# Quartered first loads, a later weight product and a new order of work around batch 2 in a gated attention and FFN kernel

**Profile.** How to read it: one execution, slowest core, us unless ns; L and a number is a source line. 1 busy time by engine, 2 the same in 40 slices (tenths; PEclk the granted TensorE clock), 3 DMA queues, 4 the chain that set the end, 5 groups by cost and what they waited for, 6 DMA issues and landing times.

```text
span 382.2 us, 6331 instructions
## 1 busy us (share of the span) xinstructions
PE 368.0 (96%) x2164; PEld 349.2 (91%) x2164; DVE 253.8 (66%) x701; ACT 169.0 (44%) x283; POOL 187.8 (49%) x119
## 2 busy tenths in 40 slices
PE   7998999687999999999999999999999999999996
PEld 7866889686999999999999999999899999998996
DVE  1388986996587865876678765876778765463601
ACT  1376766134654348244563347342572342043030
POOL 0065999458432694038541785137640682032511
PEclk9999999798999999999999999999999999999999
DMA  7999902046403164040812146030821210001102
GB/s 236 390 401 384 375 10 110 2 164 191 190 6 111 56 192 192 3 161 22 305 57 94 70 133 251 0 126 39 280 104 55 110 55 3 0 3 55 57 0 110
DMA packets 16704, 48.76 MB, mean 128 GB/s; under 512 B 2097, under 2 KB 6321, under 8 KB 16689
## 3 DMA queue, kind: packets, MB, share of 16 engines
q1 hardware_dynamic: 15952, 48.28, 34.9%
q10 hardware_dynamic: 736, 0.30, 0.3%
HBM read 40.18 MB, written 8.39 MB: 127 GB/s over the span
## 4 chain that ended last, share of the span: by engine, by line
PE 80%; POOL 9%; issue 3%; DVE 3%; DMA 2%; ACT 1%; SPq 0%; DVEq 0%; POOLq 0%
PE bank L1103 58%; PE bank L1113 8%; PE bank L1219 5%; POOL w_ext_lo L500 3%; PE bank L1133 3%; PE bank L1189 3%; DMA xd_first<-in_x_cols 2%; PE bank L1150 2%; POOL resid L488 1%; POOL cd_lo L471 1%; POOL b_up_lo L524 1%; PE bank L1159 1%; DVE xt_lo L913 1%; POOL x_rstd L460 1%; DVE x_stats L784 1%
## 5 line engine op out<-in xcount | busy, mean ns | idle before, releaser
L1103 PE MATMUL bank<-w_ext_hi,xt_hi 128*128 128x384 f32 (+1 forms) x384 | 133.2, 347 | 0.7 <-DVE xt_lo L913 0.7
L1103 PE MATMUL bank<-w_ext_lo,xt_hi 128*128 128x384 f32 (+1 forms) x384 | 130.4, 340 | 0.0
L1103 PE MATMUL bank<-w_ext_hi,xt_lo 128*128 128x384 f32 (+1 forms) x384 | 130.3, 339 | 0.0
L1103 PEld LDWEIGHTS bank<-w_ext_hi,xt_hi 128*128 128x128 f32 x384 | 73.5, 191 | 1.7 <-DVE xt_lo L913 0.9
L1103 PEld LDWEIGHTS bank<-w_ext_hi,xt_lo 128*128 128x128 f32 x384 | 73.1, 190 | 0.5 <-issue 0.2
L1103 PEld LDWEIGHTS bank<-w_ext_lo,xt_hi 128*128 128x128 f32 x384 | 72.9, 190 | 0.0
L494 POOL TENSOR_TENSOR fin<-fin,resid 128x1024 f32<-128x1024 f32 x15 | 35.9, 2393 | 20.8 <-ACT fin L637 20.8
L637 ACT ACTIVATE fin<-bank,fin_shift,fin_scale 128x384 f32<-128x384 f32 (+1 forms) x45 | 25.2, 630 | 33.8 <-PE bank L1219 29.3
L471 POOL TENSOR_TENSOR cd_lo<-cd_raw,cd_hi 128x1024 fp32r<-128x1024 f32 x12 | 28.5, 2395 | 22.3 <-ACT cd_hi L581 22.3
L488 POOL TENSOR_TENSOR resid<-x,tf_bias 128x1024 f32<-128x1024 f32 x16 | 38.0, 2395 | 0.5
L611 ACT ACTIVATE y<-x,x_neg_mean 128x1024 f32<-128x1024 f32 x16 | 18.4, 1152 | 38.1 <-DVE x_var L906 38.1
(11 more groups left out here) (136 smaller groups left out, 699.4 us busy)
## 6 DMA issues: line engine op xcount, KB each, us to landing
out<-fin SPq DMA_DIRECT2D x15, 512.0 KB, 2.6
cd_raw<-in_ctx_cols SPq DMA_DIRECT2D x14, 512.0 KB, 6.9
xd_raw<-in_x_cols SPq DMA_DIRECT2D x14, 512.0 KB, 7.7
cs_raw<-in_ctx SPq DMA_DIRECT2D x14, 512.0 KB, 4.7
x_w<-in_x SPq DMA_DIRECT2D x14, 512.0 KB, 3.2
w_ext_raw<-in_w_ext_t SPq DMA_DIRECT2D x4, 768.0 KB, 14.3
w_ext_raw<-in_w_ext_t SPq DMA_DIRECT2D x2, 784.0 KB, 12.0
cd_first<-in_ctx_cols SPq DMA_DIRECT2D x2, 512.0 KB, 6.7
```

The source lines that it names most:

```text
L1103: last = nc.tensor.matmul(dst, w_at(weights[a], k), m_at(moving[c], k), start=(k == 0 and (a, c) == PARTS[0]), stop=(k == steps - 1 and (a ...
```

**Timings so far.**

- time, median of 3: 382.4 us (382.38 to 382.41)
- profiled execution: its own time, and its span: 384.04 us, 382.2 us
- TensorE busy: 368.0 us (96%)
- VectorE, ScalarE, GpSimd busy: 253.8, 169.0, 187.8 us
- mean granted TensorE clock: 0.986
- first Gram product starts, after its loads: 9.18 us
- first y product starts: 17.06 us
- first ctx product of batch 2 starts: 91.72 us

**Computes.**

```python
t = einsum('oc,bcd->bod', Wt, ctx); g = einsum('oc,bcd->bod', Wg, ctx)
p = einsum('oc,bcd->bod', Wp, layernorm(x))
att = (p * g).sum(over each of 8 groups)
y = einsum('goi,bgid->bgod', Wz, att * t)
x1 = x + tanh(g_xattn) * (group_norm(y) * gn_w + gn_b + ctx)
h = layernorm(x1)
combine = top 2 of softmax(h @ W_router.T), made to sum to 1
lora = einsum('ner,eor->no', (h @ A.T) * combine, B) * 2
out = x1 + tanh(g_ffn) * (h @ W_base.T + b_base + lora)
```

**Modification.** At the start the columns of x and ctx of batch 0 are loaded and multiplied in quarters, not halves; the weight product comes after the whole of G(0), not in its middle; the load of Wt is issued only when the second quarter of x has landed; and four fewer warm-up products run. In the second half of batch 1, ScalarE takes the exponential of the second gate ahead of the ctx copies of batch 2, VectorE makes the low part of the second transposed gate product ahead of the new residual and sums each half of x and ctx of batch 2 right after its statistics, and GpSimd gets a new order: the first output addition comes before the scalars of x1, and the scalars of x1 behind the low parts of ctx.

```diff
-WARM = 18
+WARM = 14
@@ sync
-            for h in range(2):
-                sp.dma_start(cd_first[:, kh(h), :], ctx_cols[0][:, kh(h), :]).then_inc(cd_first_loaded[h], 16)
-                sp.dma_start(xd_first[:, kh(h), :], x_cols[0][:, kh(h), :]).then_inc(xd_first_loaded[h], 16)
+            for q in range(QUARTERS):
+                ks = slice(q * KQ, (q + 1) * KQ)
+                sp.dma_start(cd_first[:, ks, :], ctx_cols[0][:, ks, :]).then_inc(cd_first_loaded[q], 16)
+                sp.dma_start(xd_first[:, ks, :], x_cols[0][:, ks, :]).then_inc(xd_first_loaded[q], 16)
@@ gpsimd
             def step(i, prepare):
                 residual(i - 1)
-                if is_batch(i, 1):
-                    rstd_group(i)
                 if prepare:
                     cd_low(i + 1, 0)
                     cd_low(i + 1, 1)
-                if not is_batch(i, 1):
-                    rstd_group(i)
+                rstd_group(i)
                 rstd_x1(i)
                 add(i - 1, 0)
...
-            step(1, True)
+            residual(0)
+            rstd_group(1)
+            cd_low(2, 0)
+            cd_low(2, 1)
+            add(0, 0)
+            rstd_x(2)
+            ctx_low(2, 0)
+            ctx_low(2, 1)
+            rstd_x1(1)
+            add(0, 1)
@@ scalar
-            act.dma_start(wt_raw[:, :, :], wt.rearrange("(t p) c -> p t c", p=P)).then_inc(wt_loaded, 16)
             act.wait_ge(wz_cleared, 1)
...
             act.dma_start(gates[:, :], g_both.partition_broadcast(P)).then_inc(small_loaded, 16)
+            act.wait_ge(xd_first_loaded[1], 16)
+            act.dma_start(wt_raw[:, :, :], wt.rearrange("(t p) c -> p t c", p=P)).then_inc(wt_loaded, 16)
             act.wait_ge(m_done, 1)
...
             operands(2)
             hct_high(0, 0)
+            exps(0, 1)
             context(2)
-            exps(0, 1)
             finish(0, 0)
@@ vector
             group_scalars(1)
+            hct_low(0, 1)
             new_residual(1)
-            hct_low(0, 1)
 
             def next_inputs(b):
                 for t in range(T):
                     x_stat(b, t)
                     x_scalars(b, t)
-                sum_inputs(b, 0)
+                    if is_batch(b, 2):
+                        sum_inputs(b, t)
+                if not is_batch(b, 2):
+                    sum_inputs(b, 0)
                 x_shifts(b)
-                sum_inputs(b, 1)
+                if not is_batch(b, 2):
+                    sum_inputs(b, 1)
@@ tensor
             warm(WARM)
-            wait_cd(pe, 0, 0)
-            wait_xd(pe, 0, 0)
-            for t in range(T):
-                early_gram(0, t, 0)
+            for q in range(QUARTERS):
+                pe.wait_ge(cd_first_loaded[q], 16)
+                pe.wait_ge(xd_first_loaded[q], 16)
+                for t in range(T):
+                    early_gram(0, t, q, QUARTERS)
             pe.wait_ge(wt_loaded, 16)
             pe.wait_ge(wz_loaded, 16 * (P // CG))
...
             last.then_inc(m_done, 1)
-            wait_cd(pe, 0, 1)
-            wait_xd(pe, 0, 1)
-            for t in range(T):
-                early_gram(0, t, 1)
             pe.wait_ge(wm_copied, 1)
```

More of the change, by code:

```diff
@@ L55, in gated_block_kernel @@
     KH = KD // 2
+    QUARTERS = 4
+    KQ = KD // QUARTERS
     PARTS = ((0, 0), (1, 0), (0, 1))
@@ L213, in gated_block_kernel @@
         ctx_first_loaded = [sem(f"ctx_first{t}_loaded") for t in range(T)]
-        xd_first_loaded = [sem(f"xd_first{h}_loaded") for h in range(2)]
-        cd_first_loaded = [sem(f"cd_first{h}_loaded") for h in range(2)]
+        xd_first_loaded = [sem(f"xd_first{q}_loaded") for q in range(QUARTERS)]
+        cd_first_loaded = [sem(f"cd_first{q}_loaded") for q in range(QUARTERS)]
         x_loaded = [sem(f"x{t}_loaded") for t in range(T)]
@@ L331, in wait_xd @@
         def wait_xd(engine, b, h):
[L333 to L336, removed]
+            engine.wait_ge(xd_loaded[h], count(16, b - 1, 16))
         def wait_cd(engine, b, h):
[L340 to L343, removed]
+            engine.wait_ge(cd_loaded[h], count(16, b - 1, 16))
         def s_bank(b, t):
@@ L1127, in gram_ready, with early_gram @@
                     pe.wait_ge(cd_lo_ready, split_count(2, b, 2))
-            def early_gram(b, t, h):
+            def early_gram(b, t, part, parts):
                 weights, moving = (xd_raw, cd_raw) if b else (xd_first, cd_first)
-                for k in range(h * KH, (h + 1) * KH):
+                for k in range(part * KD // parts, (part + 1) * KD // parts):
                     last = nc.tensor.matmul(s_bank(b, t), weights[:, k, t * P:(t + 1) * P], moving[:, k, :],
                                             start=k == 0, stop=k == KD - 1)
-                if h == 1:
+                if part == parts - 1:
                     last.then_inc(s_done, 1)
@@ L1293, in _ @@
             wait_xd(pe, 1, 0)
-            early_gram(1, 0, 0)
+            early_gram(1, 0, 0, 2)
             sum_means(0)
-            early_gram(1, 1, 0)
+            early_gram(1, 1, 0, 2)
             sum_vars(0)
@@ L1300, in _ @@
             for t in range(T):
-                early_gram(1, t, 1)
+                early_gram(1, t, 1, 2)
             for t in range(T):
@@ L1304, in _ @@
             early_y(1, 0)
+            early_y(1, 1)
             transposes(0, (0, 1))
-            early_y(1, 1)
             ctx_rows(1)
```

**Estimate beforehand.** The prediction took TensorE to bound nearly the whole span. Its terms, x1 2 us later, about 1.3 us for the low clock, minus 1.2 us at the start, were summed to +2.1 us; forecast 384.2 us, range 379.4 to 386.2.

**Outcome.** The kernel now needs 2.2% more time.

The changed kernel takes 390.78 us (median of 4, 389.92 to 392.05) against 382.39 us: ratio 1.0222, 95% interval 1.0191 to 1.0254. It is slower, as forecast, but by 8.4 us and not by 1.8; the time lies above the range. The profiled execution has a span of 390.3 us (before 382.2) and a time of 392.05 us (before 384.04).

The account below looks back on a forecast made before the run.

Parts of the forecast that it names:

- the prediction's term for the start: Start of the kernel: smaller loads let G(0) begin earlier, later loads and column sums pace the rest; minus 1.2 us.
- take turns: Second half of batch 1: VectorE and GpSimd seem to alternate; from 66.9 us the turns are 4.7 + 2.4 + 2.4 us.
- the earlier gate's gain: Second half of batch 1: earlier exponential removes VectorE's idle 2.94 us, and so the gate's 3.0 us wait and slow stretch.
- the moved addition: GpSimd's addition of 2.41 us moves from 81.16 us to just ahead of x1, which starts 2 us later.
- the slower clock: After its Gram products TensorE idles some 8 us in one piece, resuming at low clock: about 1.3 us more.
- The same length of work in either order: From x1's start at 74.17 us on, the work before the ctx product of batch 2 is equally long in both orders.
- The strongest way to the other side: If VectorE and GpSimd don't block each other there, x1 starts 4 us earlier: 378.6 us; chance of faster 0.36.

**Why the direction was right and the size wrong.**

**The main cause: the load of Wt, issued late, holds up the start.** The load was issued when the second quarter of x had landed, at 7.64 us, when the DMA engines were busy nearly throughout (share 0.95 to 1.07 from 8 to 24 us). It took 10.8 us to land, against 7.4 us when it was issued at 1.01 us, ahead of the rest. The weight product ran at 18.44 us; with Wt's load alone put back in front it ran at 15.78 us, right behind the whole first Gram product, and before the change, in the middle of that, at 12.71. The copy of its result and the column sums on ScalarE follow it, so the first attention product (the first that reads the normalised x) came at 30.63 us, with Wt back in front at 26.03, and before at 24.37. TensorE stood at half clock from 16 to 24 us (granted 0.50), and its first four y products took 3.78 us instead of 1.88. With Wt's load alone put back in front, the kernel took 387.35 us instead of 390.78, and the ratio to the kernel before was 1.009 (1.0055 to 1.0126), clear of the whole change's 1.0222 (1.0191 to 1.0254): 3.4 us by the medians, 5 us by the ratios.

**The step that failed** is the prediction's term for the start, "minus 1.2 us, roughly estimated". It counted that smaller loads let the first Gram product begin earlier, and that was so (6.25 against 9.18 us). It named later loads and the column sums as what paces the rest, but set no price on the later issue of Wt's load, though that load had taken 7.4 us even when it went first, nor on the chain behind the weight product. The new start alone took 387.57 us against 382.85: plus 4.7 us (3.9 us by the ratio 1.0102, interval 1.0062 to 1.0142). That is an error of 5 to 6 us, most of the miss (390.78 against the forecast of 384.2). The prediction's own sum is also off by a little: plus 2.1 us on 382.4 us makes 384.5, and nothing in it accounts for the 0.3 us down to 384.2.

**The direction was in part luck.** The second half of batch 1, which the prediction worked out, did make the kernel slower; but the new start, which it counted as a gain, would have done so without it, and by more.

**Two smaller terms of the start** had also been left out. With Wt back in front the weight product still comes behind the whole first Gram product, so what ScalarE does after it (copy, column sums) is no longer hidden behind half of that: the attention product was 1.7 us late. With the product put back in the middle as well, that delay vanished (23.98 us), but the Gram product of batch 1 started 1.3 us late (27.41 against 26.10 us), waiting for its columns, and x itself was first read 2 us later (17.66 against 15.71 us). That kernel took 386.14 us against 383.37 (ratio 1.0074, interval 1.0048 to 1.01); this overlaps both the kernel with Wt in front (1.009) and the new order alone (1.0056), so these two terms rest on the traces and not on the times. The quartered loads thus make the loads behind them later. The traces point to their smaller pieces (from 1 to 12 us a tenth less was moved, in a third more packets, at nearly the same busy share of the DMA engines); whether it is that or the four more issues was not tried.

**The second half of batch 1: mechanism right, size somewhat high.** The prediction said that VectorE and GpSimd take turns, so that the earlier gate's gain is spent on low parts that now meet, and that the moved addition makes the new residual start 2 us later. Alone, this order cost 2.35 us (385.2 against 382.85, ratio 1.0056, interval 1.0037 to 1.0075); the forecast for it was 3.3 us (2 us plus 1.3 us for the slower clock). The two subtractions for the low part of x took 6.7 us instead of 2.35 and the first residual operation 3.0 instead of 1.28. Its record began when it had before (74.26 against 74.17 us), but it now held the wait for the addition and ended 1.8 us later. With the addition cut to 8 columns the residual took 1.27 us and the kernel 383.81 us. Two terms were mis-sized. "The same length of work in either order" was one: the ctx product came 1.4 us late and not 2, since from the end of the first residual operation to it the new order needs 15.8 us (77.27 to 93.10) and the old one 16.3 (75.45 to 91.72). The slower clock was the other: the span grew by 2.2 us (384.4 against 382.2), which leaves 0.8 us behind the ctx product and not 1.3 (in the traces of the four other kernels with this order 0.1 to 1.2 us). The Trainium skill ("SBUF — State Buffer", section "SBUF: two separate sides") states that VectorE and GpSimd share a port pair as an exclusive lock, held for the whole instruction, and that an operation of VectorE with two SBUF inputs takes part in it, against an operation of GpSimd that reads SBUF. By that rule the trace agrees: a small operation of VectorE lasted 2.01 us beside GpSimd, and 8 columns on GpSimd lasted 1.19 us beside VectorE.

**The strongest way to the other side**, that the engines don't block each other there, is refuted by those same times. The wait of 3.0 us for the second gate and its slow stretch did go, as the forecast said, but the time was only moved: the wait for the low part of ctx grew from 2.3 to 6.7 us.

**The parts do not add.** By the medians the new start alone and the new order alone make 4.7 plus 2.35, or 7.1 us, and together they cost 8.4; by the spans 3.7 plus 2.2, or 5.9, against 8.1. The traces show two reasons. About 1 us lies between executions: with the new start alone Wt landed 9.8 us after its issue and the attention product was 5.2 us late, in the whole change 10.8 and 6.3 us. And with the new start alone the wait ahead of the ctx product shrank from 2.3 to 0.8 us and its products ran at 0.49 us from the first instead of 0.79, so 5.2 us of delay cost 3.7 us of span. With the whole change that wait is 6.7 us and the first product takes 0.79 us again.

**What to carry to other kernels.**

When a load is moved later, price it by the landing time under the traffic that it will then meet, and follow what hangs on it: here the weight product, the copy of its result, and the sums behind that on ScalarE, which works in its program's order. An earlier first product is no gain while the last input of the same chain comes later: here the first Gram product began 2.9 us earlier and the kernel was slower. Before work is moved between VectorE and GpSimd, lay their operations with two SBUF inputs side by side in time: an idle gap filled on one of them may lengthen the other by as much.

**What the runs showed of the hardware that had not been expected.**

- A load of 256 KB on a nearly idle queue took 10.8 us to land (9.8 us with the new start alone) while the other queue kept the DMA engines busy, against 7.4 us when it was issued first: a queue of its own did not let it pass quickly.
- Two subtractions on VectorE and two on GpSimd, 2.35 and 4.68 us when they did not meet, took 6.7 and 5.7 us when they did: neither engine went through first, and the times fit that they alternated, one operation each.
- The first ctx product of batch 2 took 0.49 us behind a wait of 0.8 us, and 0.79 us behind waits of 2.3 us and of 6.9 us alike. Ahead of the same products, the short wait left 1.5 us less span behind them than the wait of 2.3 us did, and the wait of 6.9 us 0.8 us more (three kernels that waited 7.6 us: 0.1 to 1.2 us more).
